# One phase for the norm, the gates and the experts of three mixture layers, with a running sum in PSUM in layer 0

## What was changed

Each mixture becomes one phase (layer 0's with both norms and the update). `Norm` and `Router` are classes whose methods put one step on one engine's list, so that a layer writes its own order.

- Norm: VectorE copies the variances out of PSUM with the epsilon, POOL raises them to -0.5, and four products with the identity spread the result.
- Router: VectorE itself splits the gates into the three parts, in the layout by rows (`w3`); PE turns them, ScalarE copies each chunk once.
- Loads are issued first on SP; PE, not ScalarE, waits for them.
- Layer 0 goes chunk by chunk in pairs of experts (128x1024 for VectorE). Its products have two banks (2, 3) and 24 buffers; 20 products come ahead of the turn. VectorE sums pairs 5, 6, 7 (in the last chunk 4 to 7) in PSUM banks 4 and 5, POOL pairs 0 to 4 (0 to 3) in SBUF; `store_chunk` joins both.
- Layer 1 makes all 32 up products ahead of the gates, layer 2 all first and second products, kept in SBUF; layer 1's shared parts are put among the down products.

```diff
+class Norm:
+    def spread_back(self, pe, c):
+        pe.wait_ge(self.rstd_ready, c + 1)
+        for k in range(self.PER):
...
+            mm = pe.matmul(self.M.ps[:, self.spread_banks[c], k * P:(k + 1) * P],
+                           self.rstd[:, blk:blk + 1].to_broadcast([P, P]), self.M.ident[:], start=True, stop=True)
+    def save_var(self, dve, c):
+        dve.wait_ge(self.var_ready, c + 1)
+        dve.tensor_scalar(self.var[:, self.part(c)], self.M.ps[:, 2 + c, 0:self.PER], LN_EPS, None,
+                          ALU.add).then_inc(self.var_saved, 1)
+    def root(self, pool, c):
+        pool.wait_ge(self.var_saved, c + 1)
+        pool.tensor_tensor(self.rstd[:, self.part(c)], self.var[:, self.part(c)], self.power[:],
+                           ALU.pow).then_inc(self.rstd_ready, 1)
+class Router:
+    def choose(self, dve):
...
+        done(dve.tensor_copy(w3[:, :, 0:E], w[:]))
+        done(dve.tensor_tensor(self.rest[:], w[:], w3[:, :, 0:E], ALU.subtract))
+        done(dve.tensor_copy(w3[:, :, 32:32 + E], self.rest[:]))
+        dve.tensor_tensor(w3[:, :, 64:64 + E], self.rest[:], w3[:, :, 32:32 + E], ALU.subtract).then_inc(self.parted, 1)
+    def turn(self, pe, c):
...
+            if self.full is not None:
+                pe.matmul(self.M.ps[96:96 + self.E, self.TURN_BANKS[c], at], self.w[:, blk, :], self.M.ident[:], ...)
+            mm = pe.matmul(self.M.ps[0:96, self.TURN_BANKS[c], at], self.w3[:, blk, :], self.M.identb[:], ...)
+    def take(self, act, c):
+        act.wait_ge(self.turned, c + 1)
+        if self.full is not None:
+            act.activation(chunk(self.full, c), self.M.ps[96:96 + self.E, self.TURN_BANKS[c], :], ACT.Copy)
+        act.activation(chunk(self.parts, c), self.M.ps[0:96, self.TURN_BANKS[c], :], ACT.Copy).then_inc(self.gates_in, 1)
 def moe_l0(nc, M, D):
+    E, K, R, AHEAD, SINGLE = 16, 8, 24, 20, 10
+    DVE_SUMS, POOL_SUMS = [(6, 7)] * 3 + [(4, 6, 7)], [(1, 2, 3, 4)] * 3 + [(1, 2, 3)]
 # tensor
+                def proj(u):
+                    if u >= 2:
+                        pe.wait_ge(relu_ready, u - 1)
+                    pe.matmul(M.ps[:, 2 + u % 2, :], we[:, e, :], chunk(M.h, c), ...).then_inc(proj_ready, 1)
+                def spread_pair(p):
+                    if p >= 2:
+                        pe.wait_ge(weighed_ready, p - 1)
...
+                for u in range(NCH, AHEAD):
+                    proj(u)
+                for c in range(NCH):
+                    G.turn(pe, c)
+                pe.wait_ge(G.gates_in, NCH)
+                for p in range(len(pairs)):
+                    spread_pair(p)
+                    upto = min(done + (1 if p < SINGLE else 2), len(units))
...
 # vector
+                def add(c, k):
+                    dve.wait_ge(weighed_ready, c * K + max(k, DVE_FIRST) + 1)
...
+                    dve.tensor_tensor(dve_sum, dve_sum, slot(c, k), ALU.add).then_inc(dve_added, 1)
+                def store_chunk(c):
+                    dve.wait_ge(pool_added, pool_sums(c, K - 1))
+                    dve.tensor_tensor(dve_sum, dve_sum, pool_sum[:, c], ALU.add).then_inc(joined, 1)
...
+                for p, (c, k) in enumerate(pairs):
+                    weigh(p)
...
+                    if k == DVE_FIRST - 2 and c:
+                        store_chunk(c - 1)
+                store_chunk(NCH - 1)
 # scalar: three relus, then the scores, then the other relus up to AHEAD, then the four takes
 def moe_l1(nc, M, D):
 # tensor, behind the norm
+                for c in range(NCH):
+                    G.logits(pe, c)
+                    if c < 3:
+                        first(c)
+                for u in range(3, U):
+                    first(u)
+                for c in range(NCH):
+                    G.turn(pe, c)
+                pe.wait_ge(hidden_ready, U)
+                for s in range(S):
+                    shared_up(0, s)
+                pe.wait_ge(G.gates_in, NCH)
+                spread(0)
+                spread(1)
+                for u, (c, e) in enumerate(units):
+                    if u + 2 < U:
+                        spread(u + 2)
+                    second(u)
+                    if e in (2, 5) and c < NCH - 1:
+                        shared_up(c + 1, e // 3)
+                    if e == E - 1:
+                        shared_down(c)
 def moe_l2(nc, M, D):
+    E, TURN_AT = 8, 12
+                second(0)
+                for t in range(2, U):
+                    if t == TURN_AT:
+                        for c in range(NCH):
+                            G.turn(pe, c)
+                    first(t)
+                    second(t - 1)
+                second(U - 1)
+                pe.wait_ge(G.gates_in, NCH)
+                spread(0)
+                spread(1)
+                for u in range(U):
+                    third(u)
+                    if u + 2 < U:
+                        spread(u + 2)
```

More of the change, by code:

```diff
@@ L338, in _ @@
                     sp.wait_ge(loaded, 16 * len(loads))
[L341 to L348, removed]
 class Plan:
@@ L1412, in moe_l0 @@
-        units = [(e, c) for e in range(E) for c in range(NCH)]
-        with phase(nc, "cleared", "proj_ready", "spread_ready", "relu_ready", "weighed_ready", "summed") as (
-                block, cleared, proj_ready, spread_ready, relu_ready, weighed_ready, summed):
+        fin = sb("l0_final", [P, 2])
+        was = sb("x_before", [P, N])
+        first = Norm(nc, M, ctx, M.x, M.h, lambda b: fin[:, 0:1], lambda b: fin[:, 1:2])
+        norm = Norm(nc, M, ctx, M.x, M.h, lambda b: M.mod[:, 0, 4, b:b + 1], lambda b: M.mod[:, 0, 3, b:b + 1],
+                    mean_banks=(6, 7), spread_banks=(0, 1, 6, 7))
@@ new lines, in spread_pair @@
+                def spread_pair(p):
+                    c, k = pairs[p]
+                    if p >= 2:
+                        pe.wait_ge(weighed_ready, p - 1)
+                    for i in range(2):
+                        mm = G.spread(pe, M.ps[:, 6 * (p % 2) + i, :], 2 * k + i, c)
+                    mm.then_inc(spread_ready, 1)
+                for N_, ready in ((first, None), (norm, x_made)):
+                    for c in range(NCH):
+                        if c >= 2:
+                            N_.variance(pe, c - 2)
+                        if ready is not None:
+                            pe.wait_ge(ready, c + 1)
+                        N_.mean(pe, c)
+                    N_.variance(pe, 2)
+                    N_.spread_back(pe, 0)
+                    N_.variance(pe, 3)
+                    for c in range(1, NCH):
+                        N_.spread_back(pe, c)
@@ new lines, in shared_down @@
+                def shared_down(c):
+                    pe.wait_ge(gated_ready, S * (c + 1))
+                    for s in range(S):
+                        mm = pe.matmul(M.ps[:, 6 + c % 2, :], shared[:, 2, s, :], gated[:, c % 2, s, :], start=False,
+                                       stop=s == S - 1)
+                    mm.then_inc(down_ready, 1)
+                for c in range(NCH):
+                    if c >= 2:
+                        norm.variance(pe, c - 2)
+                    norm.mean(pe, c)
@@ L1551, in moe_l2, with _ @@
+                    if e == 1 and c:
+                        add(c - 1)
+                    if e in (4, 7) and c < NCH - 1:
+                        gate(c + 1, e // 6)
+                add(NCH - 1)
+            @block.gpsimd
+            def _(pool):
+                norm.set_power(pool)
+                G.make_ids(pool)
+                for c in range(NCH):
+                    norm.root(pool, c)
 def moe_l2(nc, M, D):
-    E = 8
+    E, TURN_AT = 8, 12
     with ExitStack() as ctx:
@@ new lines, in _ @@
+                for c in range(NCH):
+                    if c >= 2:
+                        norm.variance(pe, c - 2)
+                    norm.mean(pe, c)
+                norm.variance(pe, 2)
+                norm.spread_back(pe, 0)
+                norm.variance(pe, 3)
+                for c in range(1, NCH):
+                    norm.spread_back(pe, c)
+                pe.wait_ge(small_in, 32)
+                pe.wait_ge(weights_in, 48)
+                for c in range(NCH):
+                    pe.wait_ge(norm.normed, c + 1)
+                    G.logits(pe, c)
+                    if c < 2:
+                        first(c)
```

767 lines of the change are left out of this document (469 added, 298 removed).

## The computation

```python
# layer 0: 16 experts, gates = softmax, two best kept
x = x0 + gain * layernorm(attention_out)
h = layernorm(x) * scale + shift
x = x + gain2 * sum_e gate[:, e] * relu(h @ W[e].T + b[e])
# layer 1: 8 experts and two shared parts, gates from a sigmoid
x = x + gain2 * (sum_e (gate[:, e] * gelu(h @ up[e])) @ down[e] + (silu(h @ s1) * (h @ s3)) @ s2)
# layer 2: 8 experts of three products, gates = softmax with bias, taken for the first two experts' scores
x = x + gain2 * sum_e gate[:, e] * (relu(relu(h @ w1[e] + b1[e]) @ w2[e] + b2[e]) @ w3[e] + b3[e])
```

## Where the time went without the edit

| | |
|---|---|
| median of 3 runs | 2921.97 us (2913.94 to 2925.87) |
| the profiled execution | 2907.15 us, its span 2905.4 us |
| PE busy | 2400.9 us, 83% |
| VectorE, ScalarE, POOL busy | 64%, 48%, 19% |
| mean granted clock | 0.894 |

### Its profile

The page is one execution under the profiler, slowest core; times in us unless marked ns, Lnnn a source line. Parts: engine busy times, 40 slices in busy tenths (PEclk is TensorE's granted clock), DMA queues, the critical chain, the costliest instruction groups (busy, mean ns, idle before and its releaser), DMA issues. The chain is left out here.

```text
span 2905.4 us, 38072 instructions
## 1 busy us (share of the span) xinstructions
PE 2400.9 (83%) x12564; PEld 1002.7 (35%) x12564; DVE 1846.2 (64%) x4413; ACT 1386.4 (48%) x2373; POOL 548.1 (19%) x636
## 2 busy tenths in 40 slices
PE   6799999999999999998669797884556696999638
PEld 4333334343434334333233323331122342333215
DVE  3686767777777777775145675358998324877242
ACT  2365666666666666666235132345232331566420
POOL 1111011111101111100019001006895001100000
PEclk8799999999999999999669898997899795999868
DMA  2221222221222222220000000003343012222020
GB/s 89 81 87 44 77 65 69 82 79 49 79 73 67 69 65 68 72 69 25 30 21 1 22 1 26 0 11 112 128 145 108 1 40 70 66 74 77 20 88 15
DMA packets 77453, 171.61 MB, mean 59 GB/s; under 512 B 23049, under 2 KB 38665, under 8 KB 73163
## 3 DMA queue, kind: packets, MB, share of 16 engines
q1 hardware_dynamic: 77258, 169.18, 18.7%
HBM read 128.41 MB, written 39.71 MB: 58 GB/s over the span
## 5 line engine op out<-in xcount | busy, mean ns | idle before, releaser
L1066 ACT ACTIVATE sb_prob<-ps 128x512 f32<-128x512 f32 (+1 forms) x1520 | 806.6, 575 | 486.2 <-PE ps L856 307.7
L830 PE MATMUL ps<-sb_k_stack_half,sb_q_stack_half 78*128 78x512 bf16 (+3 forms) x1920 | 590.8, 342 | 55.4 <-DMA sb_q_stack_half<-q_rows 23.8
L856 PE MATMUL ps<-sb_q_stack_half,sb_k_stack_half 81*128 81x128 bf16 (+2 forms) x2240 | 570.9, 312 | 54.3 <-ACT sb_prob L1066 52.1
L967 DVE TENSOR_REDUCE sb_row_max<-ps 128x1 f32<-128x512 f32 x640 | 432.7, 687 | 142.3 <-PE ps L830 140.3
L976 DVE CUSTOM_DVE_ANT_0 sb_masked_scores<-ps,sb_mask_row,sb_row_max 128x128 bf16<-128x128 f32 (+3 forms) x640 | 341.9, 545 | 94.0 <-PE ps L830 90.8
L976 DVE CUSTOM_DVE_ANT_0 sb_masked_scores<-ps,sb_mask_row 128x128 bf16<-128x128 f32 (+3 forms) x640 | 283.3, 488 | 172.5 <-PE ps L830 171.7
L856 PEld LDWEIGHTS ps<-sb_q_stack_half,sb_k_stack_half 81*128 81x128 bf16 x2240 | 202.1, 99 | 388.4 <-ACT sb_prob L1066 188.3
L877 PE MATMUL ps<-sb_prob,sb_v_first_half 128*9 128x512 f32 (+3 forms) x2560 | 301.9, 545 | 0.2 <-ACT sb_o_raw L1073 0.2
L830 PEld LDWEIGHTS ps<-sb_k_stack_half,sb_q_stack_half 78*128 78x128 bf16 x1920 | 184.7, 100 | 266.4 <-DVE sb_row_max L976 80.6
L2257 PE MATMUL ps<-sb_read_out,sb_ident 128*128 128x512 f32 x256 | 140.5, 681 | 118.4 <-DVE sb_read_out L2344 112.4
L2311 POOL TENSOR_TENSOR sb_inflow<-sb_delta_u,sb_b_spread 128x1024 f32<-128x1024 f32 x64 | 201.3, 3161 | 26.3 <-DVE sb_states L2333 19.0
(11 more groups left out here) (360 smaller groups left out, 3267.3 us busy)
## 6 DMA issues: line engine op xcount, KB each, us to landing
sb_q_stack_half<-q_rows SPq DMA_DIRECT2D x240, 96.0 KB
sb_k_stack_half<-k_rows SPq DMA_DIRECT2D x40, 576.0 KB
o_rows<-sb_o_raw SPq DMA_DIRECT2D x80, 256.0 KB, 2.3
sb_b_spread<-b_rows SPq DMA_DIRECT2D x32, 512.0 KB, 4.7
sb_c_spread<-c_rows SPq DMA_DIRECT2D x32, 512.0 KB, 3.5
sb_k_stack_half<-k_rows SPq DMA_DIRECT2D x40, 288.0 KB
q_rows<-sb_qk_parts SPq DMA_DIRECT2D x60, 128.0 KB, 2.1
k_rows<-sb_qk_parts SPq DMA_DIRECT2D x60, 128.0 KB, 2.1
```

The costliest lines, as they stand in the source:

```text
L830: pe.matmul(M.ps[:, k % RING, 0:hi - lo], qst[half][0:S1_ROWS, s, j, at:at + P], kst[half][0:S1_ROWS, s, lo // CH, j, 0:hi - lo], start=Tr ...
L856: mm = pe.matmul(bank[:, x * w + lo:x * w + hi], kst[half][0:S2_ROWS, s, t // 4, j, t % 4 * P:(t % 4 + 1) * P], qst[half][0:S2_ROWS, s, j, ...
L967: dve.reduce_max(rowmax[:, tau % 3, 0, at:at + 1], M.ps[:, k % RING, 0:w], AX_X).then_inc(first_done, 1)
L1066: act.activation(prob[:, st % PROB_STEPS, heads[0]:heads[-1] + 1, a:CH], scores.rearrange("p (j q) -> p j q", j=len(heads)), ACT.Exp).then ...
```

## Forecast, written ahead of the run

It took PE to bound the expert stages of layers 1 and 2, POOL's sum layer 0's, with PE idle in serial chains ahead; savings 32.8 + 24.3 + 23.9, say 81, from the 2921.97 median gave 2841 us, range 2820 to 2864.

## On the chip

The edit saved 2.5% of the run time.

The changed kernel takes 2835.44 us (median of 10 runs; before, 2913.48 in as many), 78 us less by the medians. The ratio, taken from all runs, is 0.9748, 95% interval 0.9714 to 0.9782, which is 73 us. The profiled execution took 2839.7 us for a span of 2837.9.

What follows compares the result with a forecast made beforehand.

Steps and rivals of the forecast that it cites:

- step from turn to weighing: Layer 0, 50 to 53.6 us: small transposes 1.7, gate-row copies ending 1.3 later, two spreads and way to VectorE 0.6.
- The unknown price: Layer 0: a VectorE addition with an input and the output in PSUM, unseen before, taken near 1.25 us.
- The lower bound of 1.20: Layer 0: lowest price in us for VectorE's PSUM addition; 13 x 0.05 gained, not worth counting.
- the 29 products: Layer 1: products from the fourth on, 0.86 us each, from 22.8 to 47.7 us, with the choice under them.
- The chain of 7.3 us: Layer 1: turned chunk, copies, silu with table load, shared product, two VectorE operations; first weighing done at 55.0 us.
- PE's 51.2: Layer 1, after first weighing: PE alone, 32 seconds, 30 spreads, 12 shared ups, 8 shared downs, 51.2 us.
- the transposes 5.3: Layer 2: f32 and bf16 transposes amid the products, 48 passes of 0.11 us, 5.3 us.
- the first weighing with the thirds 39.2: Layer 2: first weighing 1.4 us, then 32 third products and spreads and four bias products 37.8 us.
- None of that in a layer is my value: All three layers: no slow-clock spell counted; one per layer would cost up to 4.9 us each, 14 in all.
- The dear sum: Layer 0 rival: VectorE's PSUM additions are dear and become the bound; saving 70, 2852 us; chance 15%.
- The slower case: Rival: throttle holds PE at 1.2 GHz in the expert parts' long product streams; all of it 3056 us; chance 3%.
- The missing overlap: Rival: an in-order queue holds PE until the choice is done; nine barriers, four table loads saved, 12 us, 2910; 4%.

## Review

### Why the prediction came out as it did

- **Layer 0 came out step by step, with 1.3 us more saved than said.** Logits at 32.5 (32.8 said), choice 43.4 (44), products 49.2 (50), weighing 52.8 (53.6), pairs 2.15 apart, VectorE alone for 15.2 us at the end, last update at 119.1 (120.6). In the step from turn to weighing two sizes cancelled: the small transposes took 1.06 us for 1.7, and the way from them to the weighing 2.5 for 1.9.
- **The unknown price was right, with part of its reason missing.** An addition in PSUM takes 1.233, near the 1.25. I drew on the weighing's price; the run with the sum in SBUF shows what makes it cheap: one input not in SBUF, while POOL adds there. The lower bound of 1.20, from the row for SBUF, would not have held: in SBUF beside POOL the same additions take 1.416 in the mean.
- **Layer 1: 2.7 us too much.** The mis-sized term is the 29 products. They started at 22.3 (22.8 said) and were to take 24.9; they took 27.6 and ended at 49.9 instead of 47.7, as those behind PE's gap ran at half clock (0.63 from 1768 to 1776). The chain of 7.3 us and PE's 51.2 came out at 7.3 and 51.1, so the last addition ended at 109.2, not 107.2. The table load on the path is 1.28 us with the gelu right behind it, so the row decided and not the 2.7 of the Trainium skill (page "ScalarE: Activation LUTs", section "Terms").

```profile
1768.62 27.74 PE L1698 MATMUL ps<-sb_h_T,sb_experts_up 128*128 128x512 f32 x58 [2.28 <-ACT sb_expert_hidden L1773]
1796.20 1.06 PE L1420 MATMUL ps<-sb_ident_bf,sb_gate_parts 128*96 128x128 bf16 x16
...
1803.47 1.13 PE L1720 MATMUL ps<-sb_expert_hidden,sb_experts_down 128*128 128x512 f32 x2 [0.80 <-DVE sb_expert_hidden L1813]
```

- **Layer 2: 4.9 us too much.** Two terms were too small: the transposes 5.3, measured 7.9 (2230.44 to 2238.38), and the first weighing with the thirds 39.2, measured 41.3 (2273.82 to 2315.13). In the thirds two spread banks make a unit 1.095 us, and the bias product takes 1.05 instead of 0.86. Why the transposes were dearer no run tried: an f32 one and a bf16 one take 0.50 together where they alternate, and 16 of bf16 alone 1.06.

```profile
2230.44 0.38 PE L1418 MATMUL ps<-sb_ident,sb_gates 128*8 128x128 f32 x2
2230.76 0.26 PE L1420 MATMUL ps<-sb_ident_bf,sb_gate_parts 128*96 128x128 bf16 x1
...
2238.38 1.08 PE L1867 MATMUL ps<-sb_h_T,sb_experts 128*128 128x512 f32 x2
...
2273.82 0.60 PE L1431 MATMUL ps<-sb_gate_rows,sb_spread_rows 96*128 96x512 bf16 x2
```

- **"None of that in a layer is my value", on the slow clock,** held in layer 0 (1.00 as long as PE had work, to 1550) and missed the 2.7 us in layer 1. What I left out is that stages outside the change may lose: mamba's norm gave back 3.7 us, with PE busy for 3.00 of 3.00 us at 0.50, the 1.2 GHz level. The rule that activity releases the throttle (the Trainium skill, page "TensorE: Matmul & The Clock Gate", section "What's actually happening") isn't borne out there.
- **The rivals.** The dear sum fell (1.233). The slower case fell: the streams of products ran at 1.00 but for those behind layer 1's gap. The missing overlap was mis-priced: without overlap the kernel is still some 38 us faster than before (0.9867), where I had given it 12, because barriers and table loads are not all that the merge saves. POOL, for one, is off layer 0's path in the changed kernel: 35.4 us of additions beside 61 of VectorE, where 80.48 of 84.00 us were its own.
- **The sum.** The stages' terms were 6 us too high, 81 for 74.7, and the 7 given back in the profile were not foreseen. That the time still came out 5.6 us below the forecast is in part luck: the median of before over all ten runs is 8.5 us lower than that of the three it was worked out from, and against the ten the saving is 78 by the medians and 73 by the ratio.

Not settled: why mamba's norm ran partly at half clock in all twelve profiles of kernels with some part of the change (19.5 to 23.4 us) and in neither of the kernel before (16.21 twice). It comes with the old layer 1 too (23.43); no other cause was tried.

### What to carry to other kernels

Give VectorE a running sum in PSUM when POOL adds in SBUF: an operation's price holds only beside the same neighbour, and a row's median can hide which of two engines waited. Where an engine works alone at the end of a stage, look at how the other's work was spread ahead of it: moving products behind the gates' turn, with one addition handed to POOL, shortened the stage by 8 us without removing a product. Then time the whole, since gains of a few us in one stage can be lost in the clock of the next.

### What the runs showed of the hardware

VectorE and POOL wait for each other when both read two inputs from SBUF: an addition of VectorE's took 2.04 us instead of 1.23, one of POOL's 3.16 instead of 2.36. With one input in PSUM VectorE kept its 1.22.

The granted clock falls to 0.50 in stretches in which PE is fully busy (3.00 of 3.00 us in mamba's norm), and where it does so changes from execution to execution: one unchanged norm took 16.0 and 20.1 us in two executions of the same kernel, and the program ahead of layer 0 1449.09 and 1464.59. That sets how small a gain a single profile of this kernel can show.
